# Four graph layers on one core: one-hots and gathered adjacency kept in DRAM from layer 0 to layer 3, and layer 3's products ordered by slot group

### Which function is being tuned?

```
layer 0: e = leaky(wh_i . a_src + wh_j . a_dst)  (4 heads); softmax over adj; att @ wh
layer 1: (adj.T @ h) / column degree
layer 2: h W0' + (L h) W1' + (2 L L h - h) W2'          with L = adj
layer 3: XW = h @ W
         den = exp(leaky(s_row[:, None] + s_col[None, :], 0.01))
         num = adj @ den
         att = den / num where num != 0, else 0
         out = adj @ (att @ XW)
```

### Which lines change?

Kept one-hots and adjacency, and products by slot group.

Layer 0 now stores each tile's `G` (512 KB) and `ATc` (192 KB, now f32) to DRAM, and layer 3 loads them back. Layer 0's `one_hot` is written in the two operations that layer 3 had, so that the third group appears in both halves; `slot_weights` of that group uses partitions 64 to 127 alone, and the other half of `zc` is zeroed once by POOL. The first two one-hots of layer 0 are made before the branch. The row for nodes without an edge is written into the kept adjacency by one DMA of 4-byte pieces (`lone`). In layer 3, `one_hot3`, `Eb`, the adjacency products of `gather3` and ACT's `edges3` are gone. `num3` goes group by group, and each group waits for its own maximum.

```diff
+        kept_G = nc.dram_tensor("kept_G", (T * P, T * P), BF16).ap()
+        kept_A = nc.dram_tensor("kept_A", (T * P, NC * P), F32).ap()
 @block.sync, by_slots of layer 0, for each tile
                     sp.dma_start(rows[it % 2][:, :], tau[...]).then_inc(rows_loaded[it % 2], 16)
+                    keep_one_hot(it)
+                    if it > 0:
+                        keep_adjacency(it - 1)
+                keep_adjacency(T - 1)
...
+                sp.dma_start(kept_A.rearrange("(t p) c -> t p c", p=P)[:, P - 1, 0:P].rearrange("t i -> i t"), lone[:, :],
+                             allow_slow_non_contiguous=True).then_inc(lone_kept, 16)
+                sp.wait_ge(lone_kept, 16)
+                sp.wait_ge(acc_used, 2 * NG + 2)
+                fetch(0)
+                fetch(1)
+            def keep_one_hot(it):
+                sp.wait_ge(g_ready, 2 * it + 2)
+                sp.dma_start(kept_G[P * it:P * it + P, :], G[it % 2][:, :, :].rearrange("p j s -> p (j s)")
+                             ).then_inc(g_kept[it % 2], 16)
+            def keep_adjacency(it):
+                sp.wait_ge(e_copied, it + 3)
+                sp.dma_start(kept_A[P * it:P * it + P, :], ATc[it % 2][:, :, :].rearrange("p c i -> p (c i)")
+                             ).then_inc(a_kept[it % 2], 16)
+            def fetch(it):
+                b = it % 2
+                if it >= 2:
+                    sp.wait_ge(g3_used, it + 1)
+                sp.dma_start(G3[b][:, :, :].rearrange("p j s -> p (j s)"), kept_G[P * it:P * it + P, :]
+                             ).then_inc(g3_loaded[b], 16)
+                if it >= 2:
+                    sp.wait_ge(num3_bank, 4 * it + 4)
+                sp.dma_start(ATc3[b][:, :, :].rearrange("p c i -> p (c i)"), kept_A[P * it:P * it + P, :]
+                             ).then_inc(a3_loaded[b], 16)
+            def by_slots3():
+                for it in range(2, T):
+                    fetch(it)
 @block.gpsimd, by_slots of layer 0
+                for b in range(4):
+                    nc.gpsimd.memset(zc[b][0:HP, NC - 1, :, :], 0.0).then_inc(zc_zero, 1)
 @block.scalar
+                if within(it, -2):
+                    act.wait_ge(a_kept[b % 2], 8 * (it - b % 2))
                 nc.scalar.copy(ATc[b % 2][...], bank[2 + b % 2][:, 0:NC * P]).then_inc(e_copied, 1)
-                act.wait_ge(rp_ready, 10)
-                edges3(0, 0)
-                edges3(1, 1)
+                act.wait_ge(rp_ready, 8)
 @block.tensor
             def by_slots():
                 pe.wait_ge(pieces0_ready, 25)
+                pe.wait_ge(zc_zero, 4)
             def gather3(it, b):
-                pe.wait_ge(g3_ready, 2 * it + 2)
+                pe.wait_ge(g3_loaded[b], 8 * (it - b) + 16)
                 pe.wait_ge(e3_copied, it + 1)
-                pe.wait_ge(at3_ready, it + 1)
                 for c, (first, end) in enumerate(CHUNKS):
                     for jt in range(first, end):
-                        nc.tensor.matmul(bank[4 + b][:, P * c:P * c + P], G3[b][:, jt, :],
-                                         AT[:, jt, bass.ds(it * P, P)], start=jt == first, stop=jt == end - 1 and c > 0)
-                    if c == 0:
-                        nc.tensor.matmul(bank[4 + b][:, 0:P], Eb[...], identb[:, :], start=False, stop=True)
-                    for jt in range(first, end):
-                        last = nc.tensor.matmul(bank[4 + b][:, P * NC + 6 * c:P * NC + 6 * c + 6], G3[b][:, jt, :],
+                        last = nc.tensor.matmul(bank[4 + b][:, 6 * c:6 * c + 6], G3[b][:, jt, :],
                                                 rp[:, jt, :, :].rearrange("p w k -> p (w k)"), ...)
             def num3(it, b, p):
-                pe.wait_ge(denc_ready, 3 * it + 3)
-                pe.wait_ge(at3_ready, it + 3)
-                for c in (2 * p, 2 * p + 1):
-                    pe.wait_ge(t_ready, 4 * it + c + 1)
-                    for k in range(4):
-                        j0 = P * (4 * c + k)
-                        for part in range(NC - 1):
+                pe.wait_ge(a3_loaded[b], 8 * (it - b) + 16)
+                for part in range(NC - 1):
+                    pe.wait_ge(denc_ready, 3 * it + part + 1)
+                    for c in (2 * p, 2 * p + 1):
+                        pe.wait_ge(t_ready, 4 * it + c + 1)
+                        for k in range(4):
+                            j0 = P * (4 * c + k)
                             nc.tensor.matmul(bank[c][:, P * k:P * k + P], denc[b][:, part, j0:j0 + P],
                                              ATc3[b][:, part, :], start=k == 0 and part == 0, stop=False, ...)
+                pe.wait_ge(denc_ready, 3 * it + 3)
 @block.vector
             def one_hot(it, b):
                 dve.wait_ge(gathered, it + 1)
+                if it >= 2:
+                    dve.wait_ge(g_kept[it % 2], 16 * (it // 2))
-                nc.vector.tensor_tensor(G[b % 2][:, :, :], iota[...], slotb[...], ALU.is_equal).then_inc(g_ready, 1)
+                nc.vector.tensor_tensor(G[b % 2][:, 0:JW, :], iota[...], slotb[...], ALU.is_equal).then_inc(g_ready, 1)
+                nc.vector.tensor_tensor(G[b % 2][:, JW:T, :].rearrange("p j (h s) -> p j h s", h=2),
+                                        iota[:, HP:P]..., slotb[...], ALU.is_equal).then_inc(g_ready, 1)
+            one_hot(0, 0)
+            one_hot(1, 1)
             choose(dve, 0, *counted(by_slots, over_all))
             def tile3(it, b):
-                if within(it, 2):
-                    one_hot3(it + 2, b)
```

More of the change, by code:

```diff
@@ L106, in gnn_stack @@
         wc = [at(f"wc_{b}", B + 32 + 1.75 * b, [P, NC, WC]) for b in range(4)]
-        ATc = [at(f"ATc_{b}", B + 39 + 0.75 * b, [P, NC, P], BF16) for b in range(2)]
+        ATc = [at(f"ATc_{b}", B + 39 + 1.5 * b, [P, NC, P]) for b in range(2)]
         rows = [at(f"rows_{b}", B + 44 + 2 * b, [P, H * P]) for b in range(2)]
@@ L195, in gnn_stack @@
         mk = const("mk", [P, T])
+        lone = const("lone", [P, T])
         over3 = const("over3", [P, 1])
@@ L274, in gnn_stack @@
         rows_loaded = [sem(f"rows_loaded{b}") for b in range(2)]
+        g_kept = [sem(f"g_kept{b}") for b in range(2)]
+        a_kept = [sem(f"a_kept{b}") for b in range(2)]
+        lone_ready = sem("lone_ready")
+        lone_kept = sem("lone_kept")
+        zc_zero = sem("zc_zero")
+        g3_loaded = [sem(f"g3_loaded{b}") for b in range(2)]
+        a3_loaded = [sem(f"a3_loaded{b}") for b in range(2)]
         pc_ready = sem("pc_ready")
@@ L278, in gnn_stack @@
         rp_ready = sem("rp_ready")
-        g3_ready = sem("g3_ready")
         g3_used = sem("g3_used")
@@ L557, in over_all3 @@
                 pool.wait_ge(logits_ready, 2)
+                for b in range(2):
+                    pool.wait_ge(g3_loaded[b], 16)
+                    pool.wait_ge(a3_loaded[b], 16)
                 pool.wait_ge(qt_ready, NG)
@@ L703, in by_slots @@
                 copy_output(T - 1)
+                for b in range(2):
+                    act.wait_ge(g_kept[b], 16 * HT)
+                    act.wait_ge(a_kept[b], 16 * HT)
                 act.sem_inc(bc_copied, 48)
@@ L805, in over_all3 @@
             def over_all3():
+                for b in range(2):
+                    act.wait_ge(g3_loaded[b], 16)
+                    act.wait_ge(a3_loaded[b], 16)
                 broadcast_copies(52)
@@ L845, in inverse @@
                 nc.scalar.activation(yc[b][c][:, :], yc[b][c][:, :], ACT.Exp, scale=-1.0).then_inc(y_ready, 1)
-            def edges3(it, b):
-                act.wait_ge(g3_used, it + 3)
-                act.wait_ge(num3_bank, 4 * it + 4)
-                nc.scalar.copy(ATc3[b][:, :, :].rearrange("p c i -> p (c i)"), bank[4 + b][:, 0:NC * P]).then_inc(at3_ready, 1)
             def keep3(it, b):
@@ L1459, in finish @@
                                              ALU.subtract))
+                nc.vector.tensor_copy(lone[:, :], tcol[:, :, 0:1].rearrange("p t o -> p (t o)")).then_inc(lone_ready, 1)
                 then(nc.vector.tensor_tensor(Os[:, :, :, :], tcol[:, :, :].unsqueeze(3).to_broadcast([P, T, H, F1]),
@@ L1533, in slot_weights @@
                 for c in range(NC):
+                    ps = slice(0 if c < NC - 1 else HP, P)
                     for h in range(H):
                         last = nc.vector.scalar_tensor_tensor(
-                            zc[b][:, c, h, :], rows[b % 2][:, P * h:P * h + P],
-                            wc[b][:, c, H * F1 + h:H * F1 + h + 1], ATc[b % 2][:, c, :], ALU.max, ALU.mult)
+                            zc[b][ps, c, h, :], rows[b % 2][ps, P * h:P * h + P],
+                            wc[b][ps, c, H * F1 + h:H * F1 + h + 1], ATc[b % 2][ps, c, :], ALU.max, ALU.mult)
                 last.then_inc(pc_ready, 1)
             def by_slots():
-                one_hot(0, 0)
                 for it in range(T):
-                    if it + 1 < T:
+                    if 0 < it < T - 1:
```

(9 more changed lines are left out.)

66 lines of the change are left out of this document (27 added, 39 removed).

### What did one profiled run look like?

How to read it: one execution, slowest core, us unless ns; L and a number is a source line. 1 busy time by engine, 2 the same in 40 slices (tenths; PEclk the granted TensorE clock), 3 DMA queues, 4 the chain that set the end, 5 groups by cost and what they waited for, 6 DMA issues and landing times.

```text
span 688.5 us, 15070 instructions
## 1 busy us (share of the span) xinstructions
PE 569.2 (83%) x5741; PEld 519.8 (76%) x5741; DVE 497.5 (72%) x1001; ACT 250.0 (36%) x401; POOL 89.0 (13%) x81
## 2 busy tenths in 40 slices
PE   1688589999902998598897499999999899999797
PEld 1577589999901565497884299999899899998697
DVE  2853498888385355446767399999999999999611
ACT  2699011121003133365544123433333333333363
POOL 1119000000010001243432000000000000002041
PEclk9995699999755999699998699999999999999999
DMA  8693111111000000000000000000000000000001
GB/s 299 262 371 144 38 48 48 34 44 46 0 1 0 1 1 0 0 1 1 1 1 2 3 1 2 2 1 0 0 0 0 0 0 0 0 1 1 0 17 46
DMA packets 8355, 24.37 MB, mean 35 GB/s; under 512 B 688, under 2 KB 3696, under 8 KB 6256
## 3 DMA queue, kind: packets, MB, share of 16 engines
q1 hardware_dynamic: 7328, 23.10, 9.3%
q10 hardware_dynamic: 976, 0.59, 0.3%
HBM read 22.61 MB, written 1.08 MB: 34 GB/s over the span
## 4 chain that ended last, share of the span: by engine, by line
PE 43%; DVE 17%; issue 6%; ACT 4%; POOL 1%; DVEq 0%; ACTq 0%; POOLq 0%
PE bank L1224 15%; PE bank L1081 10%; PE bank L1059 7%; PE bank L1231 4%; PE bank L1242 4%; DVE h L1345 2%; DVE denw L1736 2%; DVE dTc L1761 2%; DVE tc L1754 2%; ACT yc L843 2%; DVE yc L1768 1%; ACT yc L845 1%; PE bank L1111 1%; DVE stats L1299 1%; DVE e L1643 1%
## 5 line engine op out<-in xcount | busy, mean ns | idle before, releaser
L1224 PE MATMUL bank<-ATc,denc 128*128 128x128 f32 x1024 | 122.5, 278 | 19.5 <-DVE denw L1736 18.6
L1224 PEld LDWEIGHTS bank<-ATc,denc 128*128 128x128 f32 x1024 | 118.1, 194 | 21.9 <-issue 18.9
L1081 PE MATMUL bank<-pcs,Ar 128*128 128x256 f32 x768 | 95.1, 287 | 7.2 <-DVEq L1331 3.7
L1081 PEld LDWEIGHTS bank<-pcs,Ar 128*128 128x128 f32 x768 | 93.9, 196 | 8.8 <-DVEq L1331 4.7
L843 ACT ACTIVATE yc<-bank 128x512 f32<-128x512 f32 x64 | 37.7, 589 | 155.5 <-PE bank L1231 155.5
L537 POOL CAST Ar<-AT 128x2048 fp32r<-128x2048 bf16 x24 | 47.4, 1984 | 312.8 <-PE bank L1231 245.1
L1019 PE MATMUL bank<-whp,G 128*128 128x136 bf16 x768 | 63.1, 226 | 8.9 <-DVE G L1523 8.9
L1242 PE MATMUL bank<-XW,yc 128*128 128x128 f32 x512 | 67.0, 285 | 2.6 <-DVE yc L1768 2.6
L1059 PE MATMUL bank<-pcs,A 128*128 128x385 bf16 x256 | 45.4, 339 | 28.7 <-DVEq L1324 28.7
L1242 PEld LDWEIGHTS bank<-XW,yc 128*128 128x128 f32 x512 | 60.8, 195 | 6.7 <-DVE yc L1768 3.0
L1535 DVE SCALAR_TENSOR_TENSOR zc<-rows,wc,ATc 128x128 f32<-128x128 f32 x192 | 51.8, 347 | 18.7 <-ACT wc L685 18.7
(11 more groups left out here) (202 smaller groups left out, 793.6 us busy)
## 6 DMA issues: line engine op xcount, KB each, us to landing
a<-in_adj SPq DMA_DIRECT2D x16, 1024.0 KB, 6.1
rows<-tau SPq DMA_DIRECT2D x16, 256.0 KB, 3.2
out<-X SPq DMA_DIRECT2D x4, 256.0 KB, 2.2
W<-in_L_gnn_W ACTq DMA_DIRECT2D x1, 192.0 KB, 6.5
attB<-in_L_gnn_att_weight ACTq DMA_DIRECT2D x1, 128.0 KB, 4.7
a3B<-in_L_gnn_a ACTq DMA_DIRECT2D x1, 128.0 KB, 8.9
W<-in_L_gnn_weight ACTq DMA_DIRECT2D x1, 64.0 KB, 1.9
W<-in_L_gnn_W ACTq DMA_DIRECT2D x1, 64.0 KB, 6.9
```

The lines of the kernel that those rows point to most:

```text
L1081: last = nc.tensor.matmul(bank[t % 2][:, 0:2 * D], Ar[t % 4][:, kt, :], pieces[:, kt, :], start=kt == 0, stop=kt == T - 1)
L1224: nc.tensor.matmul(bank[c][:, P * k:P * k + P], denc[b][:, part, j0:j0 + P], ATc3[b][:, part, :], start=k == 0 and part == 0, stop=False, ...
```

### What were the times without the change?

| | |
|---|---|
| median of 3 runs | 692.52 us (686.78 to 692.58) |
| the profiled execution | 690.29 us, its span 688.5 us |
| busy in the span | PE 569.2 us (83%), DVE 497.5 (72%), ACT 250.0 (36%), POOL 89.0 (13%) |
| mean granted clock of PE | 0.916 of 2.4 GHz |
| DMA | 24.37 MB, mean 35 GB/s |

### Did it help?

Run time went down by 5.0%.

The changed kernel took **656.79 us** (median of four executions, 653.54 to 657.51) against 691.75 (686.78 to 692.58) for the kernel before: a ratio of 0.950, 95% interval 0.944 to 0.956. In a later series it took 651.60 (six executions, 649.13 to 659.45) against 689.00, ratio 0.949 (0.943 to 0.955). One of these six, that of 659.45, counts as slow, and ratios leave slow executions out; without it the median is 650.63. The forecast was 656, its range 648 to 667.

What follows compares the result with a forecast made beforehand. DVE was taken to set layer 3's tile, with PE following 0.96 us behind. 23.5 + 1.6 + 7.4 + 0.65 + 1.1 - 0.2 = 34.1 us off 690.29 gave 656 us, range 648 to 667.

Steps and rivals of the forecast that it cites:

- DVE sets the tile, and its one-hot is the tile's price: Layer 3's steady tiles: DVE sets 15.81 us each; without the one-hot's 2.27 us its tile becomes 13.54 us.
- PE's tile near 14.0: Layer 3: PE's tile of 14.85 us without its gap becomes about 14.0; 1.8 us saved a tile, 23.5 over 13.
- saving of 0.9: gather3 in layer 3: 16 six-column products stay of its 1.49 us, saving 0.7 to 1.1 us; the middle taken.
- So the gap of 0.96 us closes: PE's wait for denw before num3 in each layer 3 tile, 0.96 us, goes by num3's new order.
- The opening, 7.4: Layer 3's start: num3 of tile 0 comes at 388.5 instead of 395.92, saving 7.4 us, bounds 6.4 to 8.9.
- The clock, 0.65: First num3 of layer 3: a shorter pause leaves the clock higher; half of 5.14 against 3.83 us, 0.65 us saved.
- The last tile, 1.6: Layer 3's last tile loses its gap of 1.58 us on PE, saving 1.6 us.
- Layer 0: as forecast in its tiles: Layer 0's tiles stay at 6.4 to 6.5 us, set by PE; DVE's added 0.1 us lies under 2.4 us slack.
- Its start was taken as 0: Layer 0's start: between 3.6 us gained, with G ready earlier, and 0.9 lost to POOL's branch and fills; 0 taken.
- the prediction's first rival: gather3's narrow products cost as much as wide ones, bound by their weights: 12.6 us lost, 669 us; chance 6%.

Runs made afterwards that it cites:

- products put back: Changed kernel with 16 products of the one-hot with the adjacency put back into each gather3, into columns nobody reads: 667.36 us, ratio 0.970.
- second profile: The changed kernel itself, unaltered, run and profiled again in a later series: 651.60 us, ratio 0.949.
- one-hot back: Changed kernel with DVE again making the one-hot in layer 3's 14 steady tiles, into a scratch buffer nobody reads: 684.26 us, ratio 0.993.
- stores twice: Changed kernel with every one-hot of layer 0 stored a second time, to a place nobody reads: 656.24 us, ratio 0.949.
- one-hot earlier: Changed kernel with layer 0's one-hot of tile it + 2 made before slot_weights of tile it: 653.08 us, ratio 0.941.
- later copies: Changed kernel with POOL's first two copies of AT for the last product held until DVE has refined the last tile: 649.49 us, ratio 0.946.

### Why was the prediction right, and which of its steps were not?

**DVE sets the tile, and its one-hot is the tile's price: shown.** Put back alone, it brings back 15.85 us a tile and 684 us.

**PE's tile near 14.0: right in kind, 0.18 too long.** `gather3` kept 0.40 us where the prediction took 0.6. It had both readings, 0.40 from the starts of six narrow products and 0.8 from their durations, and chose the middle; the starts were right. But the 1.49 that it took this from was too long as well, for it reaches to the end of the last product, under which `num3` already begins: with the products put back, `gather3` held PE for 1.30 us (from 511.58 to `num3` at 512.88 in that run). So the saving of 0.9 was nearly right (0.94 by that run, which has 16 of the 17 products), and what made the forecast long is the rest: PE's tile before, taken as 14.85 and 14.75 with the products back, and 13.95 rounded to 14.0. The 13 tiles of 13.82 us instead of 14.0 are 2.3 of the 2.4 us by which the steady tiles gained more.

**"So the gap of 0.96 us closes", by the order of `num3`: the gap closed, but the order was not the cause.** In the steady tiles the old order has no gap either once DVE is relieved, and the new order alone moves the wait to the banks. The step went wrong in taking the wait for `denw` as something by itself: on an engine that never stands still, the last result is late because the whole queue is, and a finer wait only shows the next late one. Two readings of that paragraph are off without weight for the sum: the first maximum ended 5.2 us before `num3` began, not 4, and ACT's 0.54 us is the mean of all its operations, while the two that count took 0.60 and 0.63.

**The opening, 7.4: right** (7.23, and 13.98 - 6.24 = 7.74 in the second profile), with ACT's last copy as the last step and DVE's branch of 3.06 us beside it.

**The clock, 0.65: came in one profile of six.** The pause ahead of the first 32 products fell from 5.82 to 0.67 us, and still they took 5.34 us (5.14 before), in the second profile 5.24, and 5.42 to 5.61 in three other runs with this opening and this pause (one-hot back, stores twice, one-hot earlier). The run with later copies has the same code and the same pause there, too, and took 3.84:

```profile
381.47 3.84 PE L1277 MATMUL bank<-ATc,denc 128*128 128x128 f32 x32 [0.68 <-ACT rB L862]
```

In the six us before, PE was busy for 4.73 us in the changed kernel's first profile and 4.61 in this one, and yet the clock at `num3` was 0.50 in the one and 1.00 in the other. So the step "a shorter pause before it leaves the clock higher" does not hold by itself: the term is nothing in some executions and 1.3 us in others, and what decides it stays open.

**The last tile, 1.6: lost again.** `num3` no longer waits for `denw` there, but the tail is bound by DVE, and there POOL's copies lengthen two operations of DVE by 1.57 and 1.09 us. They did so before as well, as DVE's row of the kernel before shows

```profile
626.79 2.38 DVE L1736 TENSOR_SCALAR denw<-qBw,rc 128x1024 f32<-128x1024 f32 x1
```

and POOL's at the same time:

```profile
625.94 4.99 POOL L537 CAST Ar<-AT 128x2048 fp32r<-128x2048 bf16 x2 [245.11 <-PE bank L1231]
```

DVE's is the operation behind the gap of 1.58, and the prediction took that gap for one of order. The experiment with later copies gives 1.57 back in this stretch. The order only moved the wait: with the old order PE waits 1.01 us ahead of tile 15 and then 0.62 for `yc`, with the new one not at all and then 1.90.

**Layer 0: as forecast in its tiles** (6.39 us, before and after, also with twice the stores; the 6.46 of the prediction lies between two starts of DVE). Its start was taken as 0. In the first profile the first product came 1.58 us earlier, a stall of 0.93 and the wait for the third one-hot took that back, and the low clock made it a loss of 1.23 at the first `slot_output`; in the second profile, without the fall of the clock, the first `slot_output` stood at 92.39, 1.15 earlier than before.

**How much of the agreement is luck.** The same changed kernel began layer 3 at 383.33 in one profile and at 375.26 in the other. Windows of layers 1 and 2 in the first

```profile
280.00:340.00 60.00, 52.98 (x388) 49.82 (x389) 23.98 (x41) 34.98 (x42) 21.06 (x12) 0.88 0.08 25
```

and in the second:

```profile
280.00:340.00 60.00, 52.19 (x413) 49.94 (x413) 27.93 (x49) 37.08 (x44) 23.86 (x14) 0.96 0.08 25
```

The clock was 0.88 and 0.96 in one and the same code. The ten executions of the changed kernel lie between 649.13 and 659.45. So the gain of 34.1 is confirmed in sum to within a few us, no closer, and that terms that came too large and too small cancel to 1.3 us is luck; the single terms stand by their own stretches.

### What carries over to other kernels?

Before a wait is made finer, ask whether the engine that is waited for ever stands still: if not, only taking work from it moves the end, and the finer wait buys nothing. (In the first and the last tile, where the queues are not full, it did change what PE waited for.) Where two engines are nearly full, price each relief alone and both together; here they were worth about 1, 0 and 2 us a tile. And where one engine gets faster, look through the last iteration for what now runs beside it: a copy placed "out of the way" lengthened two operations of DVE and the tail's stretch by 1.57 us. And where the clock changes from execution to execution, compare stretches, and more than one profile of each kernel.

### What did the runs show of the hardware?

- POOL's copy of 128x2048 lengthened DVE's maximum from 0.81 to 2.38 us and its product of two SBUF tiles from 0.69 to 1.77, while a DVE product with one input from PSUM stayed at 0.68 beside the same copy. The Trainium skill's "SBUF — State Buffer", section "Who interferes with whom", says that DVE and GpSimd share one pair of ports, and that DVE needs it for two SBUF inputs or in its two-port modes, but not for a single SBUF input outside them. These three rows agree with it, the first if the maximum runs in a two-port mode, which no row names.
- Sixteen products of 6 columns on 128x128 bf16 weights took 0.40 us of PE's time, 25 ns each. By the Trainium skill's "TensorE: Matmul & The Clock Gate", section "LDWEIGHTS (loading the stationary operand)", their weights alone would have taken 1.7 us, an estimate from its 128 columns / 1.2, 107 ns for each; the measurement decides, and the prediction's first rival is out.
- The clock after a pause is not the same in each execution: behind equal pauses of 3.10 us three equal products took 0.49 and 0.35 us, and behind equal pauses of 0.67 and 0.68 us the first 32 products of `num3` took 5.34, 5.24 and 3.84. No run shows what decides it.
- The first operation of DVE behind its branch into layer 3 began 3.06 to 3.08 us after the last one before it, in both profiles of the changed kernel; PE stood for 1.10 and 0.60 us after its first three products there.
